# Window attention on one core: the value projection as two jobs of three matmuls, with biases folded into the weights

**Trace summary.** One profiled execution on the slowest core, in us unless ns is written; L12 is line 12 of the kernel. 1 busy time (PEld: TensorE's weight loads), 2 busy tenths in 40 slices (PEclk: granted clock), 3 DMA queues, 4 the chain that ended last, 5 costly groups with the idle time before them and its releaser, 6 DMA issues. The chain is left out here.

```text
span 5251.8 us, 136837 instructions
## 1 busy us (share of the span) xinstructions
PE 4829.8 (92%) x38491; PEld 3599.9 (69%) x38491; DVE 3959.9 (75%) x9069; ACT 3782.5 (72%) x8406; POOL 3399.6 (65%) x6639
## 2 busy tenths in 40 slices
PE   3999999999999999999999999996898888988998
PEld 2677677776677777777777767774676666766776
DVE  4666676676667667766676767765999999999998
ACT  2777777777777777776777767775777777777777
POOL 5555555564555555555555555555888888888888
PEclk9999999999999999999999999997999999999999
DMA  3666676666666666666666667663111111111111
GB/s 76 160 169 156 159 172 163 165 158 158 166 159 166 167 158 163 164 162 161 162 159 167 160 157 171 161 162 100 65 63 59 65 65 65 65 65 65 63 65 61
DMA packets 342785, 678.47 MB, mean 129 GB/s; under 512 B 70124, under 2 KB 109288, under 8 KB 342056
## 3 DMA queue, kind: packets, MB, share of 16 engines
q1 hardware_dynamic: 334256, 668.28, 50.4%
q10 hardware_dynamic: 7800, 2.01, 0.2%
HBM read 172.57 MB, written 108.53 MB: 54 GB/s over the span
## 5 line engine op out<-in xcount | busy, mean ns | idle before, releaser
L684 DVE TENSOR_REDUCE neg_max<-ps_s 128x4 f32<-128x1024 f32 x975 | 1190.4, 1221 | 542.2 <-PE ps_s L385 534.8
L530 ACT ACTIVATE prob<-ps_t 128x1024 f32<-128x1024 f32 x972 | 995.0, 1024 | 478.9 <-PE ps_t L401 467.8
L1284 ACT ACTIVATE scaled<-ps_y,gate 128x128 f32<-128x128 f32 x3072 | 873.0, 377 | 358.3 <-PE ps_y L1227 321.0
L422 PE MATMUL ps_o<-prob,v_sb 128*32 128x256 f32 x7776 | 1027.7, 385 | 15.8 <-ACT prob L530 15.7
L1403 DVE SCALAR_TENSOR_TENSOR part<-ps_y,gate,part 128x128 f32<-128x128 f32 x2304 | 799.6, 347 | 47.5
L401 PE MATMUL ps_t<-st 97*128 97x256 f32 x3888 | 662.0, 292 | 38.5 <-DMA st<-max_rows 37.6
L1227 PE MATMUL ps_y<-e_hi,t_hi 128*128 128x512 f32 x1536 | 538.9, 432 | 167.5 <-DVE part L1403 163.8
L385 PE MATMUL ps_s<-st 96*128 96x256 f32 x3900 | 661.9, 292 | 31.6 <-DVE neg_max L684 20.1
L422 PE MATMUL ps_r<-prob,ones 128*32 128x256 f32 x5184 | 685.2, 385 | 0.0
L401 PEld LDWEIGHTS ps_t<-st 97*128 97x128 f32 x3888 | 544.1, 189 | 173.2 <-DMA st<-max_rows 76.8
L666 DVE SCALAR_TENSOR_TENSOR nat<-ps_w,qk_bias,nat 128x512 fp32r<-128x512 f32 x492 | 366.6, 745 | 369.8 <-ACT nat L569 369.8
(11 more groups left out here) (174 smaller groups left out, 11428.9 us busy)
## 6 DMA issues: line engine op xcount, KB each, us to landing
st<-nat SPq DMA_DIRECT2D x1312, 192.0 KB, 4.0
st<-nat SPq DMA_DIRECT2D x1312, 96.0 KB, 3.3
t_in<-mixed SPq DMA_DIRECT2D x101, 512.0 KB, 3.7
out_dram<-t_out SPq DMA_DIRECT2D x192, 256.0 KB, 2.0
y<-in_x_dram SPq DMA_DIRECT2D x152, 256.0 KB, 2.9
acc<-in_x_dram SPq DMA_DIRECT2D x148, 256.0 KB, 3.1
mixed<-acc SPq DMA_DIRECT2D x111, 256.0 KB, 2.5
mixed<-acc SPq DMA_DIRECT2D x185, 128.0 KB, 2.4
```

The lines of the kernel that those rows point to most:

```text
L422: mm = pe.matmul(bank[first:first + HD, cols], left, prob[:, h, half * SEQ:(half + 1) * SEQ], start=(half == 0), stop=(half == 1), tile_po ...
L530: act.activation(prob[:, 2 * pair:2 * pair + 2, :].rearrange("p h s -> p (h s)"), ps_t[:], ACT.Exp, scale=SCALE).then_inc(exp_done, 1)
L684: dve.tensor_reduce(neg_max[:, k % 2, 4 * pair:4 * pair + 4], ps_s[:].rearrange("p (a t) -> p a t", a=4), AX.X, ALU.max, negate=True).then ...
L1284: last = act.activation(scaled[:, p, slot % 2, e - ON_DVE, :], ps_y[y][1][:, (e - ON_DVE) * D:(e - ON_DVE + 1) * D], ACT.Copy, scale=gate[ ...
```

**Old kernel.**

| what | before |
|---|---|
| time, median of 3 runs | 5260.58 us (5257.56 to 5261.36) |
| time of the profiled execution | 5253.59 us |
| its span | 5251.8 us |
| PE busy | 4829.8 us (92%) |
| DVE busy | 3959.9 us (75%) |
| ACT busy | 3782.5 us (72%) |
| POOL busy | 3399.6 us (65%) |
| granted clock of PE, share of full speed | 0.986 |

**Computes.**

```python
lx = (lx - mu) * jax.lax.rsqrt(var + EPS) * ln_gamma + ln_beta    # 256 pixels x 192 channels a window
q = jnp.einsum('bsc,qc->bsq', lx, Wq)
k = jnp.einsum('bsc,qc->bsq', lx, Wk)
v = jnp.einsum('bsc,vc->bsv', lx, Wv)
...
attn = jnp.einsum('bhsd,bhtd->bhst', q, k) * scale
attn = jax.nn.softmax(attn, axis=-1)
out = jnp.einsum('bhst,bhtd->bhsd', attn, v)
```

**Patch.** The two parts of the value weights stand side by side in one tile, `wv_both` (upper part in columns 0 to 191, lower part in 192 to 383), in place of two tiles padded to 256 columns. Each half of a window's values takes three matmuls of 384, 256 and 384 columns in place of five of 256, and each half is a job of its own in the list of banks: the first stays where both halves were, the second comes behind the first part of the weighted sums. On DVE each half is read out by a reduction that adds the two parts, the second behind the last part of the maxima. The biases of the three projections are folded into the weights in the setup, so ACT copies the upper parts of queries and keys without a bias, and DVE subtracts without one. The shift of the pixel normalisation gets 1 added, for the folded biases.

```diff
 def jobs_beside(k):
...
     if k + 1 >= 0:
-        out.append(("v", k + 1))
+        out += [("v0", k + 1), ("v1", k + 1)]
...
                 def project_v(turn, k, half):
-                    bank, ps = take(turn, "v", k)
-                    for i, (a, n, z) in enumerate(((wv_hi, 0, za_hi), (wv_lo, 0, za_hi), (wv_hi, 0, za_lo),
-                                                   (wv_hi, 1, zb), (wv_lo, 1, zb))):
-                        mm = pe.matmul(ps[:, half * SEQ:(half + 1) * SEQ],
-                                       z_window(z, k)[:, half * 128:(half + 1) * 128], a[:, n, :],
-                                       start=(i == 0), stop=(i == 4))
-                    if half == 1:
-                        mm.then_inc(w_full[bank], 1)
+
+                    bank, ps = take(turn, f"v{half}", k)
+                    for i, (z, n, cols) in enumerate(((za_hi, 0, 2 * C), (za_lo, 0, SEQ), (zb, 1, 2 * C))):
+                        mm = pe.matmul(ps[:, 0:cols], z_window(z, k)[:, half * 128:(half + 1) * 128], wv_both[:, n, 0:cols],
+                                       start=(i == 0), stop=(i == 2))
+                    mm.then_inc(w_full[bank], 1)
...
                     scores(turn, k + 1, 1)
                     if k + 1 >= 0:
-                        for half in range(2):
-                            project_v(turn, k + 1, half)
+                        project_v(turn, k + 1, 0)
                     if k >= 0:
                         scores_t(turn, k, 1)
                     scores(turn, k + 1, 2)
                     if k >= 0:
                         weigh(turn, k, 0)
+                    if k + 1 >= 0:
+                        project_v(turn, k + 1, 1)
                     for group in groups_beside(k, BACK_AT):
                         for part in range(2):
                             turn_back(turn, group, part)
...
-                    act.activation(nat[:, pair % 2, 0, :, c, :], ps[:].rearrange("p (u s) -> p u s", u=2), ACT.Identity,
-                                   bias=qk_bias[:, c:c + 1]).then_inc(qk_hi_done, 1)
+                    act.activation(nat[:, pair % 2, 0, :, c, :], ps[:].rearrange("p (u s) -> p u s", u=2), ACT.Copy
+                                   ).then_inc(qk_hi_done, 1)
...
-                    dve.scalar_tensor_tensor(
-                        out=nat[:, pair % 2, 1, :, c, :], in0=ps_w[bank][:].rearrange("p (u s) -> p u s", u=2),
-                        scalar=qk_bias[:, c:c + 1], in1=nat[:, pair % 2, 0, :, c, :].bitcast(F32),
-                        op0=ALU.add, op1=ALU.subtract).then_inc(w_free[bank], 1)
-
-                def values(turn, k):
-                    bank, before = job(turn, "v", k)
+                    dve.tensor_tensor(
+                        nat[:, pair % 2, 1, :, c, :], ps_w[bank][:].rearrange("p (u s) -> p u s", u=2),
+                        nat[:, pair % 2, 0, :, c, :].bitcast(F32), ALU.subtract).then_inc(w_free[bank], 1)
+
+                def values(turn, k, half):
+                    bank, before = job(turn, f"v{half}", k)
                     dve.wait_ge(w_full[bank], before + 1)
-                    wait(dve, weighed[2], BODY * turn + k - 1)
-                    dve.tensor_tensor(
-                        v_sb[:, k % 2, :, :], ps_w[bank][:].rearrange("p (a c) -> p a c", a=2)[:, :, 0:C],
-                        v_bias[:].unsqueeze(1).broadcast_to([128, 2, C]), ALU.add).then_inc(w_free[bank], 1)
+                    if half == 0:
+                        wait(dve, weighed[2], BODY * turn + k - 1)
+                    dve.tensor_reduce(v_sb[:, k % 2, half, :], ps_w[bank][:, 0:2 * C].rearrange("p (a c) -> p c a", a=2),
+                                      AX.X, ALU.add).then_inc(w_free[bank], 1)
...
                     maxima(turn, k + 1, 1)
                     if k + 1 >= 0:
-                        values(turn, k + 1)
+                        values(turn, k + 1, 0)
                     for c in (0, 2):
                         if pair_beside(k, c) is not None:
                             qk_lower(turn, pair_beside(k, c), c)
                     maxima(turn, k + 1, 2)
+                    if k + 1 >= 0:
+                        values(turn, k + 1, 1)
```

More of the change, by code:

```diff
@@ L31 @@
 EPS_ROW, EPS_PIX = 1e-6, 1e-5
+CONSTANT = 1.0
 LOAD_AT, STATS_AT = (-18, -17, -13, -12), (-16, -15, -12, -11)
@@ L188, in attention @@
         wqk_lo = sb("wqk_lo", [128, 2, 3 * 128], F32R)
[L189 to L192, removed]
+        wv_both = sb("wv_both", [128, 2, 2 * C], F32R)
         ident = sb("ident", [128, 128])
@@ L213, in attention @@
         beta_wide = o_sb[:, 0, :, 0:128]
+        minus_ones = o_sb[:, 1, 0, 0:128]
         w_in = sem("w_in")
@@ L241, in _ @@
                 pool.memset(one_half[:, EDGE:], 0.5).then_inc(const, 1)
-                pool.memset(wv_hi[:].bitcast(F32), 0.0).then_inc(const, 1)
-                pool.memset(wv_lo[:].bitcast(F32), 0.0).then_inc(const, 1)
+                pool.memset(minus_ones, -1.0).then_inc(const, 1)
                 pool.memset(rinv[:], 0.0).then_inc(const, 1)
-                pool.wait_ge(const, 8)
+                pool.wait_ge(const, 7)
                 pool.affine_select(out=ident[:], in_=ident[:], compare_op=ALU.not_equal, fill=1.0, base=0,
@@ L250, in _ @@
             def _(pe):
-                pe.wait_ge(const, 9)
+                pe.wait_ge(const, 8)
                 pe.wait_ge(w_in, 16 * 12)
@@ L260, in _ @@
                 pe.wait_ge(w_step, 3)
-                for c in range(3):
+                for to, raw_w, w in ((ps_t[:, 512:512 + 2 * C], w_slot, scaled),
+                                     (ps_w[0][:, 0:C], w_t[:, 2, :, :], scaled_v)):
                     for n, rows in enumerate((PART, LOW)):
[L264 to L268, removed]
+                        pe.matmul(to, beta_wide[0:rows, n, :], raw_w[0:rows, n, :], start=(n == 0), stop=False)
+                        last = pe.matmul(to, minus_ones[0:rows, :], w[0:rows, n, :], start=False, stop=(n == 1))
                 last.then_inc(bias_ready, 1)
@@ L295, in _ @@
                 last.then_inc(w_step, 1)
-                dve.wait_ge(w_step, 3)
-                dve.wait_ge(const, 9)
+                dve.wait_ge(bias_ready, 1)
+                for n in range(2):
+                    for w, by in ((scaled, ps_t[:, 512:512 + 2 * C]), (scaled_v, ps_w[0][:, 0:C])):
+                        last = dve.scalar_tensor_tensor(out=w[:, n, :], in0=by, scalar=1.0 / (CONSTANT * C),
+                                                        in1=w[:, n, :], op0=ALU.mult, op1=ALU.add)
+                last.then_inc(w_step, 1)
+                dve.wait_ge(w_step, 4)
                 dve.tensor_copy(wqk_hi[:], scaled)
-                dve.tensor_copy(wv_hi[:, :, 0:C], scaled_v).then_inc(w_step, 1)
-                dve.wait_ge(w_step, 4)
+                dve.tensor_copy(wv_both[:, :, 0:C], scaled_v).then_inc(w_step, 1)
+                dve.wait_ge(w_step, 5)
                 dve.tensor_tensor(wqk_lo[:], scaled, wqk_hi[:].bitcast(F32), ALU.subtract)
[L302 to L305, removed]
+                dve.tensor_tensor(wv_both[:, :, C:2 * C], scaled_v, wv_both[:, :, 0:C].bitcast(F32), ALU.subtract
+                                  ).then_inc(w_step, 1)
         x_in = [sem(f"x_in{p}") for p in range(2)]
@@ L877, in pixel_scales @@
                     rstd(pool, done, settle, t, pix_scale[:, par, 0, :], pix_scale[:, par, 1, :],
-                         minus_half[:, 0:QROWS]).then_inc(pix_ready, 1)
+                         minus_half[:, 0:QROWS], CONSTANT).then_inc(pix_ready, 1)
                 def add_window(turn, k):
@@ L970 @@
 FAR = -3.0e38
-CONSTANT = 1.0
 AUX_JOBS = (("turn0", 22), ("turn1", 22), ("logits", 19))
```

**Forecast.** PE's fixed order in the attention was taken as the bound. The 78 us saved in columns would be lost: 65 us net from the maxima wait and repaid half, plus 70 us at back1, giving 5390 us, range 5290 to 5460.

**Effect.** The edit cost 2.8% of the run time.

The changed kernel takes 5413.16 us (5405.58 to 5416.37, 4 runs) beside 5260.97 us of the kernel before on the same chip: a ratio of 1.0278, interval 1.0246 to 1.0309; the medians differ by some 152 us. Divided by 324 windows that is 0.47 us a window.

A forecast was written before the change was run, and what follows sets the result against it.

The forecast's parts named there:

- both delays: PE waiting on DVE: for the maxima, with half the values paid later, 65 us; at back1 for a bank, 70 us.
- Columns saved, 78 us: Value matmuls on PE: 2048 columns streamed in place of 2560, 0.24 us less a window if pace goes by columns.
- Value matmuls hide the maxima: Before the third scores, PE arrives 0.7 us earlier but waits for DVE's second maxima, gaining only about 0.25 us.
- The second half paid again, 0.48 us: Second half of the values behind the first weighted sums costs PE 0.48 us; about 0.2 us more a window net.
- back1 waits for the bank, 0.5 us in 144 windows: Second transpose back takes the second half's bank, which DVE reads only behind the last maxima: 70 us more.
- Gaps elsewhere: PE's gaps at a DMA of the maxima or lower key parts absorb both delays: near 5190 us; chance of faster 0.12.
- Lighter copies give little back: The lighter copies of queries and keys were expected to give little time back; no size given.
- The rival that blames DVE's second read: Follow-up rival: DVE's second read of the values, 0.55 us a window, causes the loss; no chance given.

The follow-up runs named there:

- move alone: Kernel before, with only the second half's five value matmuls put behind the first weighted sums and DVE's one read behind the last maxima: 5475.69 us, ratio 1.0422.
- The fold alone: Changed kernel with its folded biases, but the values as before (five matmuls of 256 columns a half, old place, one read): 5244.04 us, ratio 0.9985.

**Why the prediction was right, and where its steps were off.**

The change made the kernel slower, 5260.97 to 5413.16 us, where the prediction said 5390 us with a range of 5290 to 5460. The main cause is the place of the second half of the values in PE's order. With nothing changed but that place (five matmuls moved behind the first weighted sums, DVE's one read behind the last maxima), the kernel took 5475.69 us beside 5249.51, a ratio of 1.0422. In this, as in the whole change, the matmuls are paid again at the new place, and in 4 windows of 9 the second transpose back, back1, waits for their bank. The whole change, with three matmuls in place of five, the fold and a second job and read, ends some 76 us lower, at 1.0278.

The prediction named both delays, and that they came to the measured sum is in part luck. It put the first at 0.2 us in each window, 65 us; windows without transposes back grew by 0.36 us on average from 300 to 3300 us, which would be some 117 us over all 324. It put the second at 70 us; windows with transposes back grew by 0.64 us, 0.28 us more than the others, some 40 us over 144 windows, though the wait for the bank alone is longer (below).

- **Columns saved, 78 us.** The prediction let the time of the matmuls go by columns, 2560 to 2048. Whole change and move alone differ by 76 us (55 to 97 with both intervals), which is near by luck. Only at the new place is the half shorter, 0.57 beside 0.70 us from its first matmul to the next piece, some 42 us. At the old place three matmuls instead of five won nothing: from the first value matmul to the first weighted sum there were 2.15 us in both kernels. The fold alone gave about 8 us by its ratio, 0.9985; what the rest of the 76 us is, the runs leave open.
- **Value matmuls hide the maxima.** The prediction said that PE would win only 0.25 us at the old place and wait there. The wait is right, the gain was put too high. In the window read 0.21 us were won up to the third scores (1.69 us from the first value matmul before, 1.48 us after), and 0.11 us up to the weighted sums (2.26 to 2.15); in a window without transposes back it was 0.11 us too (2.25 to 2.14). With four matmuls, 0.48 us, simply left out at the old place of the kernel before, each window became only 0.19 us shorter. So it was shown that most of this work had been free there. The prediction named the maxima as what PE waits for; the exponential ahead of the second transposed scores belongs beside them: PE's idle time before those scores rose from 0.5 to 51.3 us in 3000 us, that for the maxima from 17.5 to 28.2 us.
- **The second half paid again, 0.48 us.** In a window without transposes back it took 0.58 us from its first matmul to the next piece, but the third transposed scores, which had followed the weighted sums before, then took 0.47 us in place of 0.58. So this term was right: the two together cost 0.47 us more.
- **back1 waits for the bank, 0.5 us in 144 windows.** The wait exists, and at 0.46 us the size was nearly right: in the window read, half and transposes back took 1.79 us where the transposes alone had taken 0.85, 0.94 us more, of which 0.48 us are the columns. The reason for its length was wrong. The prediction had DVE's read held up by the last maxima. In the trace the maxima ended at 2013.70 and DVE waited 0.30 us more for the matmuls of that half; it read until 2014.57, and back1 began at 2014.62. With the half put behind the transposes back and the second weighted sums there, the kernel took 5332.10 us, 83 us less than the whole change by the ratios (62 to 103 with both intervals). With DVE's reads cut from 552 to 353 ns this wait fell too, by PE's weight loads from 54.1 to 30.0 us in 3000 us, and the time stayed at 5409.03 us as another wait rose; how much of the bank's wait reaches the end is not settled closer than that.
- **Gaps elsewhere.** The sum gave them nothing, and they were the prediction's way to the other side. A part of the delay did go there: PE's wait ahead of the transposes to pixel order, for the read of the lower parts of queries and keys, fell from 20.4 to 0.2 us in 3000 us. It was too little to turn the result.
- **Lighter copies give little back.** The fold alone came to a ratio of 0.9985 (0.9973 to 0.9998).

The rival that blames DVE's second read falls. DVE was busier by 125 us, which is near the loss, but with reads of half the columns the kernel still took 5409.03 us. DVE has idle time to spare: it stood 534.3 us ahead of its maxima in the changed kernel, nearly all of it waiting for PE's scores.

The order of the matmuls is what makes a place matter. No piece of PE moved into the idle time ahead of the third scores in any window read here. The Trainium skill, "TensorE: Matmul & The Clock Gate", section "Step-by-step: what each phase is for", says that matmuls stay in program order and that only weight loads are pulled ahead; the trace agrees, with 0.37 us idle before the third scores at 2011.57 and the value matmuls that stand later in the order starting at 2013.24.

**What to carry to other kernels.**

On an engine with a fixed order, cost a piece by what the engine would do in its place if it were gone: 0.48 us of matmuls left out of a gap were worth 0.19 us, and half of the values moved out of the gap cost more than the packing saved. Count the gain up to the piece behind the wait: of 0.21 us won before it, 0.11 us were left after it. When one job on a ring of two buffers becomes two, follow which later job inherits each buffer, and when its reader gets there. To fill a gap with other work can move the wait to the next consumer: the weighted sums put ahead of the third scores made the kernel 1.5% slower still (1.0433 beside 1.0278).

**What the runs showed of the hardware.**

Matmuls of 384 and 256 columns follow each other at these distances in the changed kernel, with two of 512 columns ahead of them (timeline, start us and duration us first):

```profile
2020.16 0.39 PE L447 MATMUL ps_w<-zb,wqk_hi 128*128 128x512 f32 x1
2020.39 0.40 PE L447 MATMUL ps_w<-zb,wqk_lo 128*128 128x512 f32 x1
...
2021.58 0.34 PE L454 MATMUL ps_w<-wv_both,za_hi 128*128 128x384 f32 x1
...
2021.76 0.28 PE L454 MATMUL ps_w<-wv_both,za_lo 128*128 128x256 f32 x1
...
2021.88 0.34 PE L454 MATMUL ps_w<-wv_both,zb 128*128 128x384 f32 x1
```

From start to start that is 0.23 us for 512 columns, 0.18 for 384 and 0.12 for 256, at a granted clock of 1.00: the pace goes nearly by columns. The durations of single matmuls, 0.28 to 0.40 us, overlap and don't give the pace. The Trainium skill, "TensorE: Matmul & The Clock Gate", section "Back-to-back issue gap", gives N / 2.4 + 2.5 ns for a lone pair of matmuls, 216, 163 and 109 ns here, and a faster 131 ns for 512 columns in a sustained stream; the trace is near the first and not at the second.

On DVE the sum over two parts of 192 columns out of PSUM cost as much as the addition of a bias to 384 columns out of PSUM, 552 beside 558 ns, though it writes half as many values. On ACT the copy without a bias (Copy) is shorter than the one with it (Identity), 593 beside 684 ns for the same 128 x 512.
